# Routed rows of a mixture of experts in 16 blocks of 256 rows and 7 half blocks of 128, in place of 23 blocks of 256

## The chip, the cores and the metric

The kernel runs on one core of a Trainium2 chip. The metric is the device time of one execution in microseconds, as the median of several. Engines are called TensorE (PE; PEld is its weight load), VectorE (DVE), ScalarE (ACT), GpSimd (POOL) and SyncE (SP, which here only issues transfers).

## The reference

One transformer layer on x of 4 x 512 tokens, 256 wide, in float32: an attention part (16 heads, 4 key/value heads, 128 wide), then a mixture of experts. Only the second is changed:

```python
xt = layernorm(x).reshape(2048, 256)
scores = sigmoid(xt @ w_router.T)                 # 8 experts
topk_w, topk_i = top_k(scores, 2)
topk_w = topk_w / sum(topk_w)
comb[t, topk_i[t]] += topk_w[t]
gate = silu(einsum('th,eih->tei', xt, wg)); up = einsum('th,eih->tei', xt, wu)   # i = 640
out = einsum('te,teh->th', comb, einsum('tei,ehi->teh', gate * up, wd))
out += the same with the 2 shared experts (sg, su, sd), unweighted
x = x + out
```

Each token goes to 2 of 8 experts, so there are 4096 routed rows, spread over the experts as the data has it.

## The kernel before

The program has two parts: attention (to about 636 us) and the experts. The second runs through 16 shared blocks of 256 rows (8 for each shared expert) and then 23 routed blocks of 256 rows. While the first shared blocks run, VectorE works out from the router's scores which row of `slots_dram` each of the 4096 routed rows goes to (`count_blocks`, `first_slots`, `second_slots`), and which expert owns which block (`block_owners`); GpSimd scatters the rows. Each expert's rows start at a multiple of 256, so 16 blocks would do for 4096 rows if they were even, and 7 more cover the remainders. All 23 are computed, whatever the data; unused rows are zeros and are added to rows of the output that are cut off.

All products are made of three matmuls of type float32r: each operand is split in a high part (ScalarE, a copy, `high`) and a low part (VectorE, a subtraction, `low`), and lo x hi, hi x lo and hi x hi are summed (`product`, lines 1411 to 1414).

A block n is:

- `turn`: 4 transposes of the 256 x 256 rows into the PSUM bank `xt`, from where ScalarE makes `xT_hi` and VectorE `xT_lo`.
- `gate_up` for three pairs of 128-wide slices of the 640 inner columns (2, 2 and 1 slices): weights are stationary (128 x 128), x moves (256 columns); 24, 24 and 12 matmuls into the banks `gu`.
- `silu` (ScalarE), `times_up` (VectorE, gate x up), `h_high` and `h_low`, pair by pair.
- `down` by the same pairs: h is stationary, the down weights move (256 columns); 12, 12 and 6 matmuls into `dn0` and `dn1`.
- `results`: VectorE scales each 128 rows by their weight in `meta` into `y`, and GpSimd adds them to `out` by an indirect transfer with addition.

The weights of all experts lie in `resident`. Since a routed block has an expert that only the data tells, its weights are split anew for each block, in five pieces (3 of 1024 columns, one of 512 and one of 256) into one single buffer `ew_hi`/`ew_lo`, each piece as soon as the block before has used it (`piece_high`, `piece_low`). Each engine reads the expert's number from the table `owner` (`expert_of`, a register load).

The order of the work is written out by hand on each engine in a function `work(n, ...)`, and the engines meet only at semaphores. On TensorE block n is: gate_up pair 1, turn of n + 1, down pair 0, gate_up pair 2, down pair 1, gate_up pair 0 of n + 1, down pair 2. VectorE's order is: times_up 1, h_low 1, piece 0 of n + 1, `xT_lo` of n + 1, the last piece of n, times_up 2, piece 1, h_low 2, pieces 2 and 3, times_up 0 of n + 1, results of n, h_low 0 of n + 1. The routed blocks are a loop of two blocks; SyncE loads the rows of block n + 2 once n + 1 is turned, and `meta` of a block once the adds of the one before have landed.

## Time and profile before

| | |
|---|---|
| median of 3 runs | 1115.44 us (1115.02 to 1115.58) |
| profiled execution | 1117.38 us, its span 1115.6 us |
| mean granted TensorE clock | 0.979 |
| TensorE busy | 1043.4 us (94%) |
| TensorE weight load | 959.7 us (86%) |
| VectorE busy | 773.2 us (69%) |
| ScalarE busy | 680.1 us (61%) |
| GpSimd busy | 399.6 us (36%) |

The profile page gives busy time, the span in 40 slices, the transfer queues, the chain of work that ended last, and the costliest groups of instructions. The rows below come from the views behind it: instructions in order of time ("start, us, engine, line, op, tiles", where a bracket tells how long the engine sat idle before and what released it), busy times in stretches, the chain in order of time, and the queues. A busy TensorE is not one at its peak: matmuls overlap, so start to start is the measure of their pace. PEclk is the granted clock as a share of 2.4 GHz.

### The profile page before, as it was taken

The page shows a single profiled execution, that of the slowest core. Times are in us where ns is not written, and L with a number is a line of the kernel's source. Part 1 is how long each engine was busy: PE and PEld are TensorE (multiplying, and loading weights), DVE is VectorE, ACT ScalarE, POOL GpSimd, SP SyncE. Part 2 cuts the span into 40 slices and gives each one's busy share as a digit, 9 for nine tenths or more (in the row PEclk, how much of TensorE's full clock was granted, in tenths as well). Part 3 has the DMA queues.
Part 4 walks back from the last instruction along what each step waited for, and adds up shares of the span by engine and source line. Part 5 has one row for each costly group of instructions (what it writes and reads, how often), then busy time and mean ns, then how long its engine had stood idle before and what let it go on. Part 6 is the DMA issues. An engine that isn't in the chain of part 4 may idle for free. (4 is left out here: it accounts for less than half of the span.)

```text
span 1115.6 us, 21863 instructions
## 1 busy us (share of the span) xinstructions
PE 1043.4 (94%) x7360; PEld 959.7 (86%) x7360; DVE 773.2 (69%) x2123; ACT 680.1 (61%) x1439; POOL 399.6 (36%) x485
## 2 busy tenths in 40 slices
PE   6799999999999999999996589999999999999995
PEld 5689888898888888888985469999999999999995
DVE  6777776787667877768775256435446878787874
ACT  6777667776677776677774152334336666666663
POOL 2545544545444455445544000730000232222222
PEclk9899999999999999999998889999999999999998
DMA  9600000000000000000000155973231333232332
GB/s 282 160 1 16 4 12 15 16 16 1 15 15 16 1 16 15 1 16 15 11 11 10 49 216 197 309 277 123 85 127 51 48 47 47 47 47 48 48 48 29
DMA packets 54856, 69.93 MB, mean 63 GB/s; under 512 B 10496, under 2 KB 50944, under 8 KB 53504
## 3 DMA queue, kind: packets, MB, share of 16 engines
q1 hardware_dynamic: 46624, 58.64, 17.0%
q0 software_dynamic: 8160, 10.38, 6.1%
q8 instruction: 40, 0.66, 0.2%
q14 instruction: 32, 0.26, 0.1%
HBM read 43.74 MB, written 25.26 MB: 62 GB/s over the span
## 5 line engine op out<-in xcount | busy, mean ns | idle before, releaser
L261 POOL TENSOR_TENSOR probs<-probs,rinv 128x256 f32<-128x256 f32 (+3 forms) x252 | 176.1, 730 | 180.9 <-DVE rinv L532 180.9
L1412 PE MATMUL gu<-xT_hi,ew_lo 128*128 128x256 f32 x780 | 220.6, 283 | 4.6 <-issue 2.6
L1414 PE MATMUL gu<-xT_hi,ew_hi 128*128 128x256 f32 x780 | 217.6, 279 | 0.0
L1413 PE MATMUL gu<-xT_lo,ew_hi 128*128 128x256 f32 x780 | 217.4, 279 | 0.0
L1062 POOL DMA_INDIRECT out<-y,meta x46 | 71.7, 1559 | 301.1 <-DVE y L1353 294.1
L508 DVE CUSTOM_DVE_ANT_0 probs<-scores,mask 128x256 f32<-128x256 f32 (+3 forms) x252 | 118.9, 489 | 76.8 <-issue 76.7
L340 ACT ACTIVATE probs<-probs,nbias,rq 128x256 f32<-128x256 f32 (+3 forms) x252 | 163.8, 652 | 0.0
L1412 PEld LDWEIGHTS gu<-xT_hi,ew_lo 128*128 128x128 f32 x780 | 147.5, 189 | 9.3 <-issue 9.3
L1413 PEld LDWEIGHTS gu<-xT_lo,ew_hi 128*128 128x128 f32 x780 | 147.5, 189 | 0.0
L1414 PEld LDWEIGHTS gu<-xT_hi,ew_hi 128*128 128x128 f32 x780 | 147.4, 189 | 0.0
L1103 ACT ACTIVATE h<-gu 128x512 f32<-128x512 f32 (+1 forms) x117 | 61.5, 526 | 138.2 <-PE gu L1414 138.2
L1209 DVE TENSOR_TENSOR h<-gu,h 128x512 f32<-128x512 f32 (+1 forms) x117 | 70.2, 600 | 98.9 <-ACT h L1103 95.5
L1181 DVE TENSOR_TENSOR ew_lo<-resident,ew_hi 128x1024 fp32r<-128x1024 f32 (+2 forms) x125 | 118.5, 950 | 0.1
L423 DVE TENSOR_TENSOR pT_lo<-flip,pT_hi 128x512 fp32r<-128x512 f32 x160 | 103.9, 681 | 19.5 <-ACT pT_hi L346 19.3
L244 POOL TENSOR_TENSOR rq<-ssq,power 128x4 f32<-128x4 f32 x80 | 82.2, 1028 | 98.1 <-DVE ssq L517 98.1
L1412 PE MATMUL dn<-ew_hi,h_lo 128*128 128x256 f32 x390 | 113.3, 291 | 2.8 <-DVE h_lo L1181 2.7
L1413 PE MATMUL dn<-ew_lo,h_hi 128*128 128x256 f32 x390 | 109.4, 281 | 0.0
L1414 PE MATMUL dn<-ew_hi,h_hi 128*128 128x256 f32 x390 | 109.3, 280 | 0.0
L1075 ACT ACTIVATE h_hi<-h 128x512 fp32r<-128x512 f32 (+1 forms) x117 | 65.4, 559 | 70.3 <-DVE h L1209 70.3
L346 ACT ACTIVATE pT_hi<-flip 128x512 fp32r<-128x512 f32 x160 | 88.7, 594 | 24.8 <-PE flip L702 24.3
L1075 ACT ACTIVATE ew_hi<-resident 128x1024 fp32r (+5 forms) x125 | 101.8, 834 | 0.0
L702 PE MATMUL flip<-ident,probs 128*128 128x128 f32 x636 | 88.5, 278 | 13.6 <-DVE pT_lo L423 9.9
(182 smaller groups left out, 2704.8 us busy)
## 6 DMA issues: line engine op xcount, KB each, us to landing
resident<-experts SPq DMA_DIRECT2D x10, 1920.0 KB, 9.0
slots_dram<-rows_out SPq DMA_DIRECT2D x2, 3047.5 KB, 23.9
xb<-slots_dram SPq DMA_DIRECT2D x23, 256.0 KB, 2.8
xb<-x2n_dram SPq DMA_DIRECT2D x16, 256.0 KB, 4.7
out<-y SPq DMA_DIRECT2D x16, 256.0 KB, 2.2
x_tok<-x SPq DMA_DIRECT2D x16, 128.0 KB, 2.4
probs<-Wq SPq DMA_DIRECT2D x8, 256.0 KB, 6.0
wo_raw<-Wo SPq DMA_DIRECT2D x4, 512.0 KB, 8.3
```

The lines of the kernel that those rows point to most:

```text
L244: pool.tensor_tensor(rq[:, slot, :], ssq[:, slot, :], power[:, :], ALU.pow).then_inc(s_rms, 1)
L261: pool.tensor_tensor(row, row, scale, ALU.mult).then_inc(s_probs, 1)
L340: nc.scalar.activation(row, row, ACT.Exp, bias=nbias[:, u, h:h + 1], scale=rq[:, s % KV, h:h + 1], accum_out=rowsum[:, u, h:h + 1]).then_i ...
L346: nc.scalar.activation(pT_hi[:, j, :], flip[t % 2][:, :], ACT.Copy).then_inc(s_pT_hi, 1)
L423: nc.vector.tensor_tensor(out_, src, f32(high_), ALU.subtract).then_inc(sem_, 1)
L508: nc.vector.tensor_tensor_reduce(out=probs_of(s, h), in0=scores[p % 2][:, 0:n_keys], in1=mask[:, SEQ - n_keys:SEQ], scale=1.0, scalar=-3.0 ...
L702: last = nc.tensor.transpose(flip[t % 2][:, h * P:(h + 1) * P], probs_of(s, h)[:, j * P:(j + 1) * P], ident[:, :])
L1075: nc.scalar.activation(out_, src, ACT.Copy).then_inc(s, 1)
L1181: nc.vector.tensor_tensor(out_, src, f32(hi), ALU.subtract).then_inc(s, 1)
L1412: nc.tensor.matmul(out_, a_lo, b_hi, start=first, stop=False)
L1413: nc.tensor.matmul(out_, a_hi, b_lo, start=False, stop=False)
L1414: return nc.tensor.matmul(out_, a_hi, b_hi, start=False, stop=last)
```

## The change

Routed rows are laid out in 16 whole blocks of 256 and 7 half blocks of 128. An expert's remainder of up to 128 rows takes a single tile of 128, counted from the end of `slots_dram`; so 39 tiles of 128 rows are computed instead of 46. The order is: two whole blocks, then seven times whole, whole, half. The last block is a half. Loops over routed blocks are gone: the code of every block is written out, with `full_work` and `half_work` on each engine.

In a half block x is stationary (128 x 128) and the gate and up weights move: 6 matmuls of 512 columns for pair 0, 6 for pair 1, 6 of 256 columns for pair 2. For that the packing of the weights has the two 128-row halves of the hidden width outermost within a pair (`pack_experts`). The result has rows on partitions, so gate x up (`half_h`) is turned by 5 transposes (`half_flip`) into free halves of `dn0`, `dn1` and `gu4`, split (`turned_high`, `turned_low`), and multiplied by the down weights in 15 matmuls of 256 columns into `xt` (`half_down`). The down weights of a half block have buffers of their own (`wd_hi`, `wd_lo`), laid over memory that is free once the rows have been scattered. The half's down product is done inside the next whole block.

`meta` of all 39 tiles is loaded at once, `y` has four tiles, and GpSimd waits for the adds of the block before by their semaphore.

```diff
+FULL = TOP * BATCH * SEQ // ROWS
+HALVES = EXPERTS - 1
+BLOCKS = FULL + HALVES
+SLOT_TILES = FULL * BT + HALVES
...
+ORDER = list(range(FULL - 2 * HALVES))
+for i in range(HALVES):
+    ORDER += [len(ORDER) - i, len(ORDER) - i + 1, FULL + i]
...
+def pieces_in(n):
+    if is_half(n):
+        return [(n + 1, 0), (n + 1, 1), (n, "down"), (n + 1, 2)] if n + 1 < END else [(n, "down")]
+    if is_half(n + 1):
+        return [(n + 1, 0), (n, LAST_PIECE), (n + 1, 1), (n + 1, 2)] + ([(n + 2, 3)] if n + 2 < END else [])
+    return [(n + 1, 0), (n, LAST_PIECE), (n + 1, 1), (n + 1, 2), (n + 1, 3)]
...
-        parts.append(both.transpose(0, 3, 1, 2, 4).reshape(e, P, 2 * KT * count * P))
+        parts.append(both.transpose(0, 3, 2, 1, 4).reshape(e, P, 2 * KT * count * P))
...
+        over = [("wd_hi", [P, IT * HID], F32R), ("wd_lo", [P, IT * HID], F32R), ("hT_hi", [P, IT, P], F32R),
+                ("hT_lo", [P, IT, P], F32R), ("half_h", [P, IT * P], F32)]
...
-            load_meta(0)
-            with sp.Fori(0, BLOCKS - 2) as at:
-                sp.wait_ge(s_turned, at + ROUTED + 2)
-                load_rows(at + 2, 2)
-                sp.wait_ge(s_added, 32 * at + 32)
-                load_meta(at + 1)
-            sp.wait_ge(s_added, 32 * (BLOCKS - 1))
-            load_meta(BLOCKS - 1)
+            load_meta()
+            for n in range(ROUTED + 2, END):
+                sp.wait_ge(s_turned, n)
+                if is_half(n):
+                    load_half(half_no(n))
+                else:
+                    load_rows(owner_of(n), 2)
...
-            def add_rows(at):
-                pool.wait_ge(s_meta, 16 * at + 16)
-                pool.wait_ge(s_y, at * BT + ROUTED * BT + RING2 + BT)
-                pool.sem_inc(s_waited, 1)
-                for a in range(BT):
+            def add_rows(n):
+                before_ = tiles_before(n)
+                pool.wait_ge(s_added, 16 * before_)
+                for a in range(1 if is_half(n) else BT):
+                    c = before_ + a
+                    pool.wait_ge(s_y, ROUTED * BT + RING2 + c + 1)
                     pool.indirect_dma_start(
                         out=out, out_offset=bass.IndirectOffsetOnAxis(
-                            ap=meta[:, a, EXPERTS:META].bitcast(mybir.dt.int32), axis=0),
-                        in_=y[:, a, :], in_offset=None, compute_op=ALU.add).then_inc(s_added, 16)
-            pool.wait_ge(s_owner, 1)
-            with pool.Fori(0, BLOCKS - 1) as at:
-                add_rows(at)
-            add_rows(BLOCKS - 1)
+                            ap=meta[:, slot_tile(n) + a, EXPERTS:META].bitcast(mybir.dt.int32), axis=0),
+                        in_=y[:, c % (2 * BT), :], in_offset=None, compute_op=ALU.add).then_inc(s_added, 16)
+            pool.wait_ge(s_meta, 16)
+            for n in range(ROUTED, END):
+                add_rows(n)
...
+            def half_work(n, mine, nxt):
+                if nxt is None:
+                    down_piece(n, mine)
+                    half_silu(n, 1)
+                    half_silu(n, 2)
+                    turned_high(n)
+                    return
+                next_turn_high(n + 1)
+                gate_piece(n + 1, nxt, 0)
+                half_silu(n, 1)
+                gate_piece(n + 1, nxt, 1)
+                half_silu(n, 2)
+                down_piece(n, mine)
+                silu(n + 1, 0)
+                turned_high(n)
+                h_high(n + 1, 0)
+                gate_piece(n + 1, nxt, 2)
...
+                sum_lower(wholes_at, wholes)
+                sum_lower(singles_at, singles)
+                step(nc.vector.tensor_scalar(limit[:, :], wholes[:, :], float(ROWS), None, ALU.mult))
...
+                step(nc.vector.tensor_tensor(tmp[:, :, :], place[:, :, :], over_t(limit[:, :]), ALU.is_lt))
+                step(nc.vector.tensor_tensor(tmp[:, :, :], tmp[:, :, :], over_t(jump[:, :]), ALU.mult))
+                step(nc.vector.tensor_tensor(place[:, :, :], place[:, :, :], over_t(shift[:, :]), ALU.add))
+                step(nc.vector.tensor_tensor(place[:, :, :], place[:, :, :], tmp[:, :, :], ALU.add))
...
+            def scaled(n, a, from_, mine):
+                c = tiles_before(n) + a
+                if c >= 2 * BT:
+                    user = [m for m in range(ROUTED, END) if tiles_before(m) <= c - 2 * BT][-1]
+                    dve.wait_ge(s_added, 16 * tiles_before(user + 1))
+                nc.vector.tensor_scalar(y[:, c % (2 * BT), :], from_[:, 0:HID],
+                                        meta[:, slot_tile(n) + a, bass.ds(mine, 1)], None, ALU.mult).then_inc(s_y, 1)
...
+            def full_work(n, before_, mine, nxt, after):
+                times_up(n, 1)
+                h_low(n, 1)
+                routed_low(n + 1, 0, nxt)
+                if is_half(n - 1):
+                    half_results(n - 1, before_)
+                    routed_low(n, LAST, mine)
+                    next_turn_low(n + 1)
+                else:
+                    next_turn_low(n + 1)
+                    routed_low(n, LAST, mine)
+                times_up(n, 2)
+                routed_low(n + 1, 1, nxt)
+                h_low(n, 2)
+                routed_low(n + 1, 2, nxt)
+                if is_half(n + 1):
+                    if n + 2 < END:
+                        routed_low(n + 2, 3, after)
+                    half_times_up(n + 1, 0)
+                else:
+                    routed_low(n + 1, 3, nxt)
+                    times_up(n + 1, 0)
+                    results(n, 2, mine)
+                    h_low(n + 1, 0)
+            def half_work(n, before_, mine, nxt):
+                if nxt is None:
+                    down_low(n, mine)
+                    results(n - 1, 2, before_)
+                    half_times_up(n, 1)
+                    half_times_up(n, 2)
+                    turned_low(n)
+                    half_results(n, mine)
+                    return
+                next_turn_low(n + 1)
+                routed_low(n + 1, 0, nxt)
+                results(n - 1, 2, before_)
+                half_times_up(n, 1)
+                routed_low(n + 1, 1, nxt)
+                half_times_up(n, 2)
+                down_low(n, mine)
+                times_up(n + 1, 0)
+                turned_low(n)
+                h_low(n + 1, 0)
+                routed_low(n + 1, 2, nxt)
...
+            def half_gate_up(n, pair):
+                pe.wait_ge(s_mul, n * NP + pair + 1)
+                to = gu[2 * pair][:, 0:2 * PAIRS[pair][1] * P]
+                for k in range(KT):
+                    last = product(to, xT_hi[:, n % 2, k, 0:P], xT_lo[:, n % 2, k, 0:P], *half_weights(pair, k),
+                                   k == 0, k == KT - 1)
+                last.then_inc(s_gu, 1)
...
+            def half_flip(n):
+                pe.wait_ge(s_mul, n * NP + NP + RING3)
+                if half_no(n):
+                    pe.wait_ge(s_hT, half_no(n) * len(HALF_HT))
+                for to, first, count_ in HALF_HT:
+                    for j in range(count_):
+                        c = (first + j) * P
+                        last = nc.tensor.transpose(to[:, j * P:(j + 1) * P], half_h[:, c:c + P], eye[:, :])
+                    last.then_inc(s_flip, 1)
+            def half_down(n):
+                pe.wait_ge(s_w, PIECE_NO[n, "down"])
+                pe.wait_ge(s_xT, n + 2 if n + 1 < END else n + 1)
+                pe.wait_ge(s_hT, (half_no(n) + 1) * len(HALF_HT))
+                for kt in range(IT):
+                    cols = slice(kt * HID, (kt + 1) * HID)
+                    last = product(xt[:, 0:HID], hT_hi[:, kt, :], hT_lo[:, kt, :], wd_hi[:, cols], wd_lo[:, cols],
+                                   kt == 0, kt == IT - 1)
+                last.then_inc(s_dn, 1)
+            def full_work(n):
+                routed_gate_up(n, 1)
+                if is_half(n - 1):
+                    half_down(n - 1)
+                else:
+                    next_turn(n + 1)
+                routed_down(n, 0)
+                if is_half(n - 1):
+                    pe.wait_ge(s_y, ROUTED * BT + RING2 + tiles_before(n))
+                    next_turn(n + 1)
+                routed_gate_up(n, 2)
+                routed_down(n, 1)
+                routed_gate_up(n + 1, 0)
+                if is_half(n + 1) and n + 2 < END:
+                    next_turn(n + 2)
+                routed_down(n, 2)
+            def half_work(n):
+                routed_gate_up(n, 1)
+                routed_gate_up(n, 2)
+                if n + 1 < END:
+                    routed_gate_up(n + 1, 0)
+                half_flip(n)
+                if n + 1 == END:
+                    half_down(n)
```

What moves on VectorE, at three places. (ISA rows are waits or register moves; `half_h` is gate x up of a half block, `wd` its down weights.)

Before, the end of a routed block and the start of the next on VectorE: product, results, remainder, and the owner loads.

```order
L1209 TENSOR_TENSOR h<-gu,h 128x512 [waits e_silu]
L1347 ISA [waits e_dn]
L1353 ISA [waits e_meta]
L1353 TENSOR_SCALAR y<-dn,meta 128x256
L1353 ISA
L1353 TENSOR_SCALAR y<-dn,meta 128x256
L1181 TENSOR_TENSOR h_lo<-h,h_hi 128x512 [waits e_h_hi]
L1389 TENSOR_LOAD owner
L1389 ISA x3
L1389 TENSOR_LOAD owner
L1389 ISA x2
```

Now, in a half block C on VectorE, between the product of its first pair and the first weight piece but one of the next whole block:

```order
L1598 TENSOR_TENSOR half_h<-gu,half_h 128x256 [waits e_silu]
L1587 TENSOR_LOAD owner
L1587 ISA x2
L1344 TENSOR_TENSOR xT_lo<-xt,xT_hi 128x512 [waits e_xT_hi]
L1344 ISA [waits e_w_hi]
L1344 TENSOR_TENSOR ew_lo<-resident,ew_hi 128x1024
L1535 ISA [waits e_added,e_dn]
L1535 TENSOR_SCALAR y<-dn,meta 128x256
L1535 ISA [waits e_added]
L1535 TENSOR_SCALAR y<-dn,meta 128x256
L1598 TENSOR_TENSOR half_h<-gu,half_h 128x256 [waits e_silu]
L1344 ISA [waits e_w_hi]
```

The register load stands behind the half's first product, and `xT_lo` and piece 0 of the next block come ahead of the results of the block before the half.

Before, the first half of a block on VectorE, from the product of pair 1 to the last piece:

```order
L1209 TENSOR_TENSOR h<-gu,h 128x512 [waits e_silu]
L1181 TENSOR_TENSOR h_lo<-h,h_hi 128x512 [waits e_h_hi]
L1218 ISA
L1181 ISA [waits e_w_hi]
L1181 TENSOR_TENSOR ew_lo<-resident,ew_hi 128x1024
L1203 REGISTER_ALU
L1181 TENSOR_TENSOR xT_lo<-xt,xT_hi 128x512 [waits e_xT_hi]
L1218 REGISTER_ALU
L1181 ISA [waits e_w_hi]
L1181 TENSOR_TENSOR ew_lo<-resident,ew_hi 128x256
```

Now, the same in a whole block that follows a half:

```order
L1373 TENSOR_TENSOR h<-gu,h 128x512 [waits e_silu]
L1344 TENSOR_TENSOR h_lo<-h,h_hi 128x512 [waits e_h_hi]
L1344 ISA [waits e_w_hi]
L1344 TENSOR_TENSOR ew_lo<-resident,ew_hi 128x1024
L1535 ISA [waits e_added,e_dn]
L1535 TENSOR_SCALAR y<-xt,meta 128x256
L1344 ISA [waits e_w_hi]
L1344 TENSOR_TENSOR ew_lo<-resident,ew_hi 128x256
L1344 TENSOR_TENSOR xT_lo<-xt,xT_hi 128x512 [waits e_xT_hi]
L1373 TENSOR_TENSOR h<-gu,h 128x256 [waits e_silu]
L1344 ISA [waits e_w_hi]
```

The result of the half (`y<-xt`) and the last piece now stand ahead of `xT_lo`.

Before, the arithmetic for the slots on VectorE, ahead of the product of pair 1 of shared block 2:

```order
L1305 TENSOR_TENSOR grid<-lower,blocks 128x64 [waits e_rt]
L1307 TENSOR_REDUCE begin<-grid 128x8 [waits e_rt]
L1309 SCALAR_TENSOR_TENSOR place<-begin,place 128x128 [waits e_rt]
L1301 TENSOR_TENSOR tmp<-first_of,place 128x128 [waits e_rt]
L1302 TENSOR_REDUCE slot_f<-tmp 128x16 [waits e_rt]
L1209 TENSOR_TENSOR h<-gu,h 128x512 [waits e_silu,e_rt]
```

Now, the last eleven steps of it ahead of that product's row:

```order
L1467 TENSOR_TENSOR grid<-lower,singles 128x64 [waits e_rt]
L1469 TENSOR_REDUCE singles_at<-grid 128x8 [waits e_rt]
L1487 TENSOR_SCALAR limit<-wholes 128x8 [waits e_rt]
L1488 TENSOR_SCALAR shift<-singles_at 128x8 [waits e_rt]
L1490 TENSOR_TENSOR shift<-shift,limit 128x8 [waits e_rt]
L1491 SCALAR_TENSOR_TENSOR jump<-wholes_at,shift 128x8 [waits e_rt]
L1493 TENSOR_TENSOR tmp<-place,limit 128x128 [waits e_rt]
L1494 TENSOR_TENSOR tmp<-tmp,jump 128x128 [waits e_rt]
L1495 TENSOR_TENSOR place<-place,shift 128x128 [waits e_rt]
L1496 TENSOR_TENSOR place<-place,tmp 128x128 [waits e_rt]
L1480 TENSOR_TENSOR tmp<-first_of,place 128x128 [waits e_rt]
```

Four small sums and four passes over 128 elements stand where one pass stood. On TensorE the half's 15 down matmuls come between gate_up pair 1 and down pair 0 of the whole block after it, and the turn of the block after that, which writes the same bank `xt`, comes behind down pair 0 and waits for VectorE's result of the half.

## Rows read from the trace of the kernel before

**Rows 1.** a routed stretch: length, busy us per engine, clock, transfers

```profile
920.00:980.00 60.00, 59.53 (x503) 58.35 (x503) 48.97 (x76) 39.43 (x67) 16.72 (x11) 1.00 0.33 49
```

**Rows 2.** TensorE in order of time, one block: start, us, engine, line

```profile
951.73 0.60 PE L1464 MATMUL xt<-eye,xb 128*128 128x128 f32 x4
...
954.91 0.28 PE L1412 MATMUL dn<-ew_hi,h_lo 128*128 128x256 f32 x1
...
956.59 0.38 PE L1412 MATMUL gu<-xT_hi,ew_lo 128*128 128x256 f32 x1
...
959.41 0.28 PE L1412 MATMUL dn<-ew_hi,h_lo 128*128 128x256 f32 x1
...
960.12 0.28 PE L1412 MATMUL gu<-xT_hi,ew_lo 128*128 128x256 f32 x1
...
962.96 0.27 PE L1464 MATMUL xt<-eye,xb 128*128 128x128 f32 x1
```

**Rows 3.** TensorE in order of time, first and last of six 512-column matmuls

```profile
102.65 0.40 PE L619 MATMUL shared<-w_hi,xnT_lo 128*128 128x512 f32 x1
...
103.81 0.39 PE L621 MATMUL shared<-w_hi,xnT_hi 128*128 128x512 f32 x1
```

**Rows 4.** VectorE in order of time, the same block

```profile
954.64 1.22 DVE L1181 TENSOR_TENSOR ew_lo<-resident,ew_hi 128x1024 fp32r<-128x1024 f32 x1
955.77 0.69 DVE L1181 TENSOR_TENSOR xT_lo<-xt,xT_hi 128x512 fp32r<-128x512 f32 x1
956.37 0.42 DVE L1181 TENSOR_TENSOR ew_lo<-resident,ew_hi 128x256 fp32r<-128x256 f32 x1
...
960.94 0.86 DVE L1353 TENSOR_SCALAR y<-dn,meta 128x256 f32<-128x256 f32 x2
...
963.79 0.69 DVE L1209 TENSOR_TENSOR h<-gu,h 128x512 f32<-128x512 f32 x1 [1.38 <-ACT h L1103]
```

**Rows 5.** ScalarE in order of time, the same block

```profile
959.61 0.60 ACT L1103 ACTIVATE h<-gu 128x512 f32<-128x512 f32 x1 [0.56 <-PE gu L1414]
...
963.65 1.05 ACT L1075 ACTIVATE ew_hi<-resident 128x1024 fp32r x1
```

**Rows 6.** chain in time order, owner loads ahead of the first routed block

```profile
850.14 0.33 DVEq L1389
...
850.87 0.31 DVEq L1389
```

**Rows 7.** queues, 1102.7 to 1105: packets, MB, share of 16 engines

```profile
q1 hardware_dynamic: 272, 0.01, 8.4%
```

**Rows 8.** VectorE and TensorE in order of time, shared blocks 1 and 2

```profile
688.82 0.17 DVE L1293 COPY total<-tmp 128x8 f32<-128x8 f32 x1
689.02 0.28 DVE L1294 TENSOR_TENSOR place<-place,tmp 128x120 f32<-128x120 f32 x1
689.34 0.22 DVE L1296 TENSOR_TENSOR grid<-total,edge 128x64 f32<-128x64 f32 x1
...
693.47 0.38 PE L1412 MATMUL dn<-ew_hi,h_lo 128*128 128x256 f32 x1 [0.79 <-DVE h_lo L1181]
```

**Rows 9.** TensorE idle behind a transfer, clock after it, wait at 853

```profile
726.84 0.74 PE L1464 MATMUL xt<-eye,xb 128*128 128x128 f32 x4 [2.47 <-DMA xb<-x2n_dram]
...
727.00:731.00 4.00, 4.00 (x23) 4.00 (x22) 0.80 (x2) 0.60 (x1) 2.94 (x4) 0.57 1.04 389
...
853.74 0.38 PE L1412 MATMUL dn<-ew_hi,h_lo 128*128 128x256 f32 x1 [1.43 <-DVE h_lo L1181]
```

**Rows 10.** chain, VectorE and POOL in time order, last two blocks

```profile
1095.54 0.88 DVE y L1353 x2
...
1099.07 3.73 DMA out<-y,meta
...
1104.94 0.88 DVE L1353 TENSOR_SCALAR y<-dn,meta 128x256 f32<-128x256 f32 x2 [2.70 <-DMA meta<-slots_dram]
...
1108.47 1.55 POOL L1062 DMA_INDIRECT out<-y,meta  x1 [0.31 <-issue]
```

More of the change, by code:

```diff
@@ L1479, in down @@
             def down(n, pair):
-                if pair == 0:
+                if pair == 0 and (not isinstance(n, int) or n < ROUTED):
                     pe.wait_ge(s_y, n * BT + BT)
-                pe.wait_ge(s_h, n * NP + pair + 1 + RING3)
+                pe.wait_ge(s_h, fulls_before(n) * NP + pair + 1 + RING3)
                 first, count_ = PAIRS[pair]
@@ L1543, in _ @@
             work(ROUTED - 1, 1, False, True)
-            with pe.Fori(0, (BLOCKS - 1) // 2) as m:
-                for j in range(2):
-                    work(m * 2 + ROUTED + j, j, True, True)
-            work(END - 1, 0, True, False, False)
+            for n in range(ROUTED, END):
+                if is_half(n):
+                    half_work(n)
+                else:
+                    full_work(n)
 def kernel(**inputs):
```

274 lines of the change are left out of this document (216 added, 58 removed).

## The prediction

> **What bounds the kernel now.** I read the busy shares by stretch first, then TensorE's order of time over one routed block, then VectorE's and ScalarE's beside it, and last the chain and the waits at the three places that the change touches. In the routed stage TensorE has matmuls in 59.53 of 60 us, VectorE 48.97, ScalarE 39.43, at a granted clock of 1.00 [rows 1]. A whole block repeats every 962.96 - 951.73 = 11.23 us [rows 2]. Its parts, start to start: 4 transposes, 12 down and 12 gate/up matmuls 3.18; 12 down matmuls with a gap behind them 1.68; 24 gate/up 2.82, so 0.1175 each, and by that 0.36 for the transposes; 6 down 0.71; 24 gate/up 2.84 [rows 2]. The gap is about 0.28 us, and what ends it is VectorE: `xT_lo` starts at 955.77 and takes 0.69, so it ends at 956.46, and the next gate/up, which reads it, starts at 956.59 [rows 2, 4]. So TensorE's own work is 10.95 of 11.23 us, and VectorE is already just late once a block. A VectorE instruction of 1024 columns takes 1.22, one of 512 takes 0.69, one of 256 takes 0.42, and the next one starts 0.08 to 0.09 before that end (1.13, 0.60 start to start; two results 0.86 together) [rows 4]. ScalarE: 1.05 for 1024 columns, 0.60 for a silu of 512; a silu starts 0.20 after TensorE has gone on to its next group (959.61 against 959.41) [rows 2, 5].
>
> **The change on TensorE.** A half block turns the product round: x is stationary, the weights move. Gate/up becomes 12 matmuls of 512 columns and 6 of 256 instead of 60 of 256; 5 transposes turn h; down is 15 of 256 instead of 30; 2 transposes instead of 4. A 512-column matmul with 128 stationary columns repeats every (103.81 - 102.65)/5 = 0.232 [rows 3]. Sum: 12 x 0.232 + 6 x 0.1175 + 15 x 0.1175 + 7 x 0.09 = 5.9 us against 10.95, about 5 us a half, 35 us for seven, if nothing else waited.
>
> **What VectorE keeps.** A half still splits all 3840 weight columns. Its list is xT_lo of the next whole 0.69, pieces 1.22 + 1.22 + 0.69, down weights of 1280 columns 1.22 + 256/0.96 ns = 1.49, products 0.42 + 0.42 + 0.28, turned h 0.42 + 0.42 + 0.28, the next block's product and remainder 2 x 0.69, the two results before it 0.86: 9.4 us of work in a slot where TensorE needs 5.9. A pair of wholes and a half is 27.7 us of VectorE's durations (39 instructions, so about 24.5 by their spacing) beside 27.8 of TensorE's work. So a triple is worked out by walking it, not by adding one engine.
>
> **The walk of a triple A (whole, after a half), B (whole), C (half)**, from the start of A's second gate/up; DVE and ACT durations as above, 256 columns on ACT put at 0.4 like VectorE's, hand-over between them 0.04, to TensorE 0.10.
> - A: gate/up ends 2.83, the half's down product 4.59, own first down product 6.03. ACT silu 3.03 to 3.63, DVE product to 4.36, ACT piece 0 first and then h_hi to 5.09, DVE h_lo to 5.82, piece 0 to 6.96, only then the half's result, to 7.34. TensorE cannot overwrite `xt` before it: the turn starts at 7.44, an idle stretch of 1.41 us that no row of before has in a steady block. The rest follows without a wait: 9.15, 10.59, 13.41, and A ends at 14.12.
> - B: gate/up 16.95, turn 17.15, down 18.59, gate/up 19.95; h_lo lands 19.96, so down 20.06 to 21.5; the half's first product needs xT_lo at 21.42, so 21.52 to 22.9; turn 23.25; the last down waits for h_lo at 23.55, so 23.65 to 24.36.
> - C: gate/up 25.74 and 26.44. From 19.3 on VectorE has no gap: piece 3 of the next whole to 25.29, product, xT_lo to 26.2, piece 0 to 27.35. TensorE waits for that piece and starts the next gate/up at 27.45 (idle 1.0), ends 30.27, flips to 30.7; the flips' products and piece 1 are done at 29.8 and 29.6. Next A starts at 30.7.
> VectorE's backlog then ends (piece 2, about 3.1 after that start) before the next product is due at 3.67, so 30.7 repeats.
>
> **One owner load per block.** Each block now reads one register from `owner` instead of two, but in C it stands inside VectorE's gapless stretch. Two such loads start at 850.14 and 850.87, so one is 0.73 [rows 6]. It is exposed between 0 and 0.73: in the steady block two of them (1.46) fit in the 1.38 us in which VectorE sat idle before 963.79 [rows 4], so they run partly under the instruction before. I take 0.3. Triple: 31.0 us, against 3 x 11.23 = 33.69.
>
> **Sum of the routed stage.** The first triple has no half before it: A costs 11.23, not 14.12, so the triple 28.1, a gain of 5.6. Five middle ones: 5 x 2.7 = 13.5. The last: by the same walk, without a next block's pieces, B's results are ready 27.0 after its start and the half's at 32.1. An add lands 6.4 after its block's results (1096.4 to 1102.8, [rows 10]), and the half's add must wait for B's, so it is issued at 33.5; from the last issue to the end are 1115.6 - 1108.5 = 7.1, so 40.6. Before, the third block from the end began at 960.12 + 10 x 11.23 = 1072.4, so 43.2. Gain 2.6. Together 21.7. Against it one more owner load at the first routed block, where VectorE's loads stand on the chain behind the last store's landing [rows 6]: 0.6 net of the loop's own set-up.
>
> **The added slot arithmetic.** Ahead of the product of shared block 2 VectorE does 14 of these small steps more and one less: start to start 0.20 on 8 elements (688.82 to 689.02) for six of them, 0.32 on 120 (689.02 to 689.34) for three, and between the two, 0.26, for four on 64: 3.2 us [rows 8]. There it is not covered: TensorE already waits 0.79 for the h_lo behind it (693.47) [rows 8]. So +3.2, and the idle grows to about 4.0. After an idle of 2.47 us that ended at 726.84 the clock fell to its 1.2 GHz level: from 727 to 731 the mean grant was 0.57, so 4 x 0.43 = 1.7 us were lost [rows 9]. After one of 1.43 (853.74) the blocks went on at 11.23, so at 1.00 [rows 1, 9]. So I add 1.7 us, and take off 0.5 for the transfers behind, which get ahead meanwhile: 4.4, bounds 2.5 and 6. The 1.16 us more in `block_owners` falls ahead of a wait for a load and is put at nothing (0.5 if not).
>
> **Rows of slots and meta.** One load of 4992 runs of 36 bytes replaces 23 loads of 256. In the window of one such load 272 packets held 8.4% of 16 engines for 2.3 us: 11.4 ns each [rows 7]. 4992/16 x 11.4 ns = 3.6, with the 1.9 of a small one 5.4 us; it is issued about 848.3 and first needed at 859.9, so it is hidden; the two-tile transfers of rows behind it have 10 us too. What it can save is the one visible wait, 2.70 us at 1104.94 [rows 10], and that is inside the last triple's gain. The Trainium skill (DMA: Bandwidth & Descriptors, Rules for kernel authors) says to coalesce many small transfers, since under 64 KB one pays mostly overhead. By that rule alone 22 loads of 1.9 us, some 42 us, would go; the trace disagrees that they were paid, as all but the last lay beside other work.
>
> **Total.** 21.7 - 0.6 - 4.4 = 16.7. The profiled execution took 1117.38 (span 1115.6); 1117.4 - 16.7 = 1100.7, and the median of the runs was 1.94 lower than it: 1098.7 us.
>
> **Rivals.**
> 1. VectorE alone sets the triple: its next instruction starts at the printed end, not 0.08 before, over the 17 of the gapless stretch (+1.4), and the load is wholly exposed (+0.4). Triple 32.8; gain 5.6 - 1.8 + 5 x 0.9 + 1.0 = 9.3, less 5.0: 1111. For it: more of its instructions now wait on two semaphores. Against: the spacing in [rows 4].
> 2. The clock falls in every A. If the wait before the turn is 2.4 us or more instead of 1.41, it is like the 2.47 that was followed by the lower level [rows 9]: 1.0 more of waiting and about 1.7 at 1.2 GHz, six times. Triple 33.7 to 33.9: gain 5.6 - 1.0 + 0 = 4.6, less 5.0, so 1116, slower than before. Decided by that one wait. For it: the walk puts it 1 us from the point; against: 1.43 left the clock alone.
> 3. TensorE sets the pace: VectorE's pieces run ahead and no wait is left. Triple 28: gain 7.4 + 28 + 5 - 5 = 35, so 1080. Against: the half's result stands behind three VectorE steps in A, whatever their speed.
> 4. The load of meta is late. If all 1.9 us of a small load were its 16 packets per engine, 312 would take 37 us, land at 885, and hold VectorE's first result and TensorE for 25: 1123. The 11.4 ns speak against it.
> 5. That fewer rows are computed is certain from the code; no rival there.
>
> **Chances.** Forecast 0.62, rival 1 0.16, rival 2 0.09, rival 3 0.04, rival 4 0.02, the rest (0.07) a smaller mishap of several us. The forecast's own range is 1093 to 1105 (owner load 0 to 0.73 in five triples, -1.5 and +2.2; slot arithmetic -1.9 and +1.6; half a microsecond of walk error a triple, 3 either way). With rival 1 inside and part of 2, the range is 1090 to 1113. A difference of 0.2% (2.2 us) is what the runs can tell from none. Faster 0.86, same 0.04, slower 0.10.
>
> **What would show it.** Whole blocks in the first stretch still 11.2 us apart; a triple of 31.0; TensorE idle about 1.4 before the turn behind each half's down product, released by VectorE's result, and about 1.0 before the gate/up that follows a half; VectorE with hardly a gap from the middle of B into the next A; granted clock 1.00 there; an idle of about 4 us near 693 with the clock low after it; meta landing in 5 to 6 us. The prediction is wrong if the triple is outside 30 to 32.3, if the idle stands at another place, or if the shared stage grows by more than 6 us.

## The result and the profile after

| | before | after |
|---|---|---|
| median of 9 runs each | 1115.44 us (1111.25 to 1117.65) | 1106.48 us (1104.46 to 1110.09) |
| ratio | | 0.9931, interval 0.9918 to 0.9945 |
| span of the profiled execution | 1115.6 us | 1105.4 us |
| forecast | | 1098.7 us (1090 to 1113) |

The kernel became faster, by 0.7%: 9.0 us between the medians and 7.7 us by the ratio, about half of the 16.7 us forecast. From turn to turn of TensorE (the four transposes ahead of each block), the profiled executions compare as follows.

| stretch | before | after | difference | forecast |
|---|---|---|---|---|
| start to the first turn | 654.2 | 652.1 | -2.1 (code unchanged; 651.3 to 654.4 over all profiled runs here) | 0 |
| first turn to turn 18 (shared blocks) | 194.8 | 204.9 | +10.1 | +4.4 |
| turn 18 to the end (routed blocks) | 266.6 | 248.4 | -18.2 | -21.7 + 0.6 |

First the triple: a whole block A after a half, a whole block B, and a half block C. On TensorE in order of time (start, us, engine, line, operation, tiles; a bracket is idle time and its releaser) these are the half's down product, the first down product, three turns of one triple, and the first turn of the next.

```profile
972.88 0.28 PE L1695 MATMUL xt<-wd_hi,hT_lo 128*128 128x256 f32 x1
...
974.65 0.28 PE L1695 MATMUL dn<-ew_hi,h_lo 128*128 128x256 f32 x1
...
977.45 0.66 PE L1816 MATMUL xt<-eye,xb 128*128 128x128 f32 x4 [1.21 <-DVE y L1535]
...
987.31 0.38 PE L1816 MATMUL xt<-eye,xb 128*128 128x128 f32 x2
...
993.32 0.60 PE L1816 MATMUL xt<-eye,xb 128*128 128x128 f32 x4
...
1008.82 0.66 PE L1816 MATMUL xt<-eye,xb 128*128 128x128 f32 x4 [1.21 <-DVE y L1535]
```

The last row is 15.50 after the one above it, so a triple is 9.86 + 6.01 + 15.50 = 31.37 us, where three wholes took 33.69 [rows 2]. All of TensorE's waits in the steady routed stretch, 866 to 1090 (total us, times, longest):

```profile
PE xt L1816 <- DVE y L1535: 7.3, 6, 1.2
PE gu L1695 <- DVE ew_lo L1344: 4.6, 6, 0.8
PE dn L1695 <- DVE h_lo L1344: 0.6, 1, 0.6
```

They stand where the walk put them: the turn waits for the half's result (1.2, forecast 1.41), the gate/up behind a half waits for piece 0 (0.8, forecast 1.0). The stretch that answers to [rows 1] shows clock 1.00 and a TensorE that now idles 4 us of 60:

```profile
920.00:980.00 60.00, 55.81 (x436) 53.46 (x435) 48.33 (x78) 37.31 (x67) 17.72 (x10) 1.00 0.26 43
```

VectorE ahead of that turn, and in the half where the owner load stands:

```profile
975.17 0.69 DVE L1344 TENSOR_TENSOR h_lo<-h,h_hi 128x512 fp32r<-128x512 f32 x1 [0.77 <-ACT h_hi L1165]
975.78 1.22 DVE L1344 TENSOR_TENSOR ew_lo<-resident,ew_hi 128x1024 fp32r<-128x1024 f32 x1
976.91 0.48 DVE L1535 TENSOR_SCALAR y<-xt,meta 128x256 f32<-128x256 f32 x1
...
995.65 0.42 DVE L1598 TENSOR_TENSOR half_h<-gu,half_h 128x256 f32<-128x256 f32 x1
995.98 0.68 DVE L1344 TENSOR_TENSOR xT_lo<-xt,xT_hi 128x512 fp32r<-128x512 f32 x1
```

and the owner load (L1587) in the chain of work in order of time:

```profile
994.51 0.46 DVE ew_lo L1344
995.00 0.19 DVEq L1587
```

The result of the half stands behind h_lo and the 1.22 us of piece 0. From 995.65 to 995.98 is 0.33, the usual spacing of a 256-column step. The owner load stands between these two in the program, but the trace has it at 995.00, beside the 1024-column piece that VectorE works on from 994.51 to 995.73: it costs nothing there.

The slot arithmetic, VectorE's first and last step, the product behind it, and TensorE in order of time [rows 8]:

```profile
687.24 0.16 DVE L1457 COPY total<-tmp 128x8 f32<-128x8 f32 x1
...
692.67 0.28 DVE L1481 TENSOR_REDUCE slot_f<-tmp 128x16 f32<-128x128 f32 x1
692.99 0.69 DVE L1373 TENSOR_TENSOR h<-gu,h 128x512 f32<-128x512 f32 x1
...
695.12 0.58 PE L1695 MATMUL dn<-ew_hi,h_lo 128*128 128x256 f32 x1 [3.71 <-DVE h_lo L1344]
```

and the clock behind it, in windows (the number ahead of the DMA share):

```profile
694.00:696.00 2.00, 0.88 (x4) 0.88 (x5) 1.62 (x3) 1.10 (x3) 0.00 (x0) 0.50 0.57 216
696.00:698.00 2.00, 2.00 (x11) 2.00 (x11) 1.09 (x4) 0.42 (x1) 0.00 (x0) 0.50 0.00 0
698.00:700.00 2.00, 2.00 (x12) 2.00 (x11) 0.00 (x0) 0.00 (x0) 1.69 (x2) 0.50 0.13 47
700.00:702.00 2.00, 2.00 (x16) 2.00 (x16) 0.00 (x0) 0.00 (x0) 1.47 (x2) 0.82 0.25 89
```

The idle is 3.71 (0.79 before), and from 695.12 to 702 the clock loses 4.88 x 0.5 + 2 x 0.18 = 2.8 us.

What I had not foreseen is in blocks whose code did not change. A steady shared block on TensorE, before (each row is the first of its group: 24 gate/up, the turn, 12 down, 24 gate/up, 6 down, and the first gate/up of the next block):

```profile
758.64 0.28 PE L1412 MATMUL gu<-xT_hi,ew_lo 128*128 128x256 f32 x1
...
761.47 0.60 PE L1464 MATMUL xt<-eye,xb 128*128 128x128 f32 x4
...
764.74 0.28 PE L1412 MATMUL dn<-ew_hi,h_lo 128*128 128x256 f32 x1
...
766.11 0.28 PE L1412 MATMUL gu<-xT_hi,ew_lo 128*128 128x256 f32 x1
...
768.83 0.28 PE L1412 MATMUL dn<-ew_hi,h_lo 128*128 128x256 f32 x1
...
769.54 0.28 PE L1412 MATMUL gu<-xT_hi,ew_lo 128*128 128x256 f32 x1
```

and after:

```profile
775.34 0.28 PE L1695 MATMUL gu<-xT_hi,ew_lo 128*128 128x256 f32 x1
...
778.22 0.60 PE L1747 MATMUL xt<-eye,xb 128*128 128x128 f32 x4
...
781.53 0.28 PE L1695 MATMUL dn<-ew_hi,h_lo 128*128 128x256 f32 x1
...
782.98 0.28 PE L1695 MATMUL gu<-xT_hi,ew_lo 128*128 128x256 f32 x1
...
785.86 0.28 PE L1695 MATMUL dn<-ew_hi,h_lo 128*128 128x256 f32 x1
...
786.58 0.28 PE L1695 MATMUL gu<-xT_hi,ew_lo 128*128 128x256 f32 x1
```

The two groups of 24 gate/up take 2.83 and 2.72 before, 2.88 and 2.88 after; 12 down 1.37 and 1.45; the block 10.90 and 11.24. There is no idle and the clock is 1.00 in both. The duration printed for one matmul is 0.28 in all: only start to start shows it.

### The profile page after: what moved, and what is told of

Its sections match the earlier page's. It is cut to its first block and busy times, and to the rows that moved or that the text cites. A ratio compares the mean times of both kernels' runs of the same rounds, so it can differ in the third digit from the quotient of the medians.

```text
span 1105.4 us, 19971 instructions
## 1 busy us (share of the span) xinstructions
PE 1021.5 (92%) x6982; PEld 933.2 (84%) x6982; DVE 761.9 (69%) x2126; ACT 666.2 (60%) x1431; POOL 396.2 (36%) x482
## 5 line engine op out<-in xcount | busy, mean ns | idle before, releaser
L1695 PE MATMUL gu<-xT_hi,ew_lo 128*128 128x256 f32 x640 | 184.5, 288 | 7.3 <-DVE ew_lo L1344 4.6
L1696 PE MATMUL gu<-xT_lo,ew_hi 128*128 128x256 f32 x640 | 182.3, 285 | 0.0
L1697 PE MATMUL gu<-xT_hi,ew_hi 128*128 128x256 f32 x640 | 182.3, 285 | 0.0
L1695 PEld LDWEIGHTS gu<-xT_hi,ew_lo 128*128 128x128 f32 x640 | 124.0, 194 | 9.1 <-DVE ew_lo L1344 5.8
L1696 PEld LDWEIGHTS gu<-xT_lo,ew_hi 128*128 128x128 f32 x640 | 124.1, 194 | 0.0
L1697 PEld LDWEIGHTS gu<-xT_hi,ew_hi 128*128 128x128 f32 x640 | 124.0, 194 | 0.0
L1695 PE MATMUL dn<-ew_hi,h_lo 128*128 128x256 f32 x320 | 95.1, 297 | 7.5 <-DVE h_lo L1344 6.8
L622 PE MATMUL scores<-kT_hi,qT_lo 128*128 128x128 f32 (+3 forms) x256 | 88.8, 347 | 8.2 <-DVE rowmax L511 5.1
L1696 PE MATMUL dn<-ew_lo,h_hi 128*128 128x256 f32 x320 | 91.4, 286 | 0.0
L1697 PE MATMUL dn<-ew_hi,h_hi 128*128 128x256 f32 x320 | 91.3, 285 | 0.0
```

Source lines behind the costliest of these rows:

```text
L622: nc.tensor.matmul(out_, a_lo, b_hi, start=first, stop=False)
L1695: nc.tensor.matmul(out_, a_lo, b_hi, start=first, stop=False)
L1696: nc.tensor.matmul(out_, a_hi, b_lo, start=False, stop=False)
L1697: return nc.tensor.matmul(out_, a_hi, b_hi, start=False, stop=last)
```

## The experiments

All kernels were run beside the kernel before; where an interval is given the times are medians of four to nine runs, otherwise of one. The changed kernel was not run again in these rounds, in which the median of the kernel before moved between 1113.8 and 1115.4 us, so a difference from "after" is good to one or two us. "Block" is a steady shared block, "triple" whole, whole, half.

| kernel | time | ratio to before | block | triple |
|---|---|---|---|---|
| before | 1115.4 | | 10.91 | |
| after | 1106.48 | 0.9931 | 11.23 | 31.37 |
| b_order | 1122.95 | 1.0088 (1.0065 to 1.0111) | 11.23 | |
| b_pack | 1118.32 | one run | 10.91 | |
| b_pad_w | 1114.84 | one run | 10.85 | |
| a_pad | 1107.23 | 0.9946 (0.9926 to 0.9965) | 11.23 | 31.35 |
| a_ew | 1108.39 | 0.9941 (0.9920 to 0.9962) | 11.23 | 31.37 |
| a_slots | 1099.05 | 0.9864 (0.9843 to 0.9885) | 11.23 | 31.33 |
| a_res | 1099.94 | 0.9873 (0.9852 to 0.9895) | 11.23 | 30.22 |
| a_all | 1090.50 | 0.9789 (0.9767 to 0.9810) | 11.23 | 30.24 |
| a_gap64 | 1099.97 | 0.9865 (0.9843 to 0.9888) | 10.91 | 30.98 |
| a_gap128 | 1106.45 | one run | 11.12 | 31.20 |
| b_gap448 | 1122.41 | one run | 11.23 | |
| best | 1084.34 | 0.9737 (0.9717 to 0.9756) | 10.91 | 29.85 |
| a_gapx | 1104.63 | one run | 11.08 | 31.13 |
| a_gaph | 1107.72 | one run | 11.14 | 31.32 |
| a_gapw | 1101.90 | one run | 11.07 | 31.14 |

### Is it memory placement, the packing, or alignment?

The change puts `x_all` and six router tables, 16,960 + 3,072 bytes per partition, ahead of `resident`, so everything behind moves. b_order makes that move alone in the kernel before:

```diff
+        x_all = sb("x_all", [P, TILES, WIDE])
+        score, first_of, second_of = sb("score", TE), sb("first_of", TE), sb("second_of", TE)
+        tmp, count, place = sb("tmp", TE), sb("count", TE), sb("place", TE)
         resident = sb("resident", [P, EXPERTS, WCOLS])
```

> The kernel before with one edit: x_all and the six small router tables stand ahead of resident and of ew_hi/ew_lo in the on-chip memory, as in the changed kernel (20032 bytes per partition, an odd multiple of 64); no instruction changes. Question: the changed kernel's shared blocks, whose code did not change, repeat every 11.24 us against 10.91. Theory P (where the weights lie sets TensorE's pace): shared blocks repeat every 11.2 us, 24 gate/up matmuls take 2.88 instead of 2.72 to 2.83, whole routed blocks 11.35, time +7 to +10 us, so about 1123. Rival K (the order of the packed weights): 10.91, 1115. Rival V (a difference between runs): 10.91 here, or 11.24 in some runs of the kernel before as well.

The block went to 11.23 and the whole routed block to 11.43: the kernel before becomes 0.9% slower with not one instruction changed.

b_pack takes over only the new order of the packed weights:

```diff
-        parts.append(both.transpose(0, 3, 1, 2, 4).reshape(e, P, 2 * KT * count * P))
+        parts.append(both.transpose(0, 3, 2, 1, 4).reshape(e, P, 2 * KT * count * P))
```

> The kernel before with one edit: within each pair the packed weights have the hidden half outermost (k, which, m instead of which, k, m) and gate_up reads them so; everything lies where it lay. Theory P (place of the buffers): shared blocks stay at 10.91 us, time 1115. Rival K (order of the packed weights): shared blocks 11.24, time 1122 to 1125.

The shared block stays at 10.91, the routed ones alternate between 11.21 and 11.33: 0.06 a block on average, about 1.2 us in all. The packing is not the cause of the 0.32. (Its single time is 3.1 above the highest of the nine runs beside it; what the alternation does not explain of that is open.)

b_pad_w and a_pad put 64 unused bytes ahead of `resident`, in the kernel before and in the changed one, which shifts all that follows together:

```diff
+        pad = sb("pad", [P, 16])
         resident = sb("resident", [P, EXPERTS, WCOLS])
```

> The kernel before with one edit: an unused buffer of 64 bytes per partition ahead of resident, so that the weights and everything behind them lie 64 bytes higher (weights from a multiple of 128 to an odd multiple of 64; xT, h the other way). Theory P64 (it is the alignment of the stationary or moving weights to 128 bytes): shared blocks 11.24 us, 1122. Rival P-far (it is which region of the memory, by thousands of bytes, not 64): 10.91, 1115.

> The changed kernel with one edit: an unused buffer of 64 bytes per partition ahead of resident, so the weights lie at a multiple of 128 again. Theory P64: shared blocks 10.91 us, whole routed blocks 11.22, a triple 31.0 (it was 31.36); 16 shared blocks give back about 5 us and the routed stage 2 to 3, so about 1099. Rivals P-far and K: shared blocks 11.24, 1106.

Neither block changed by more than 0.06, so the 0.32 does not go by absolute 64-byte alignment. It is not without effect, though: in b_pad_w the first 24 gate/up take 2.72, the next 24 take 2.83 and the 12 down 1.42, where the kernel before has 2.83, 2.72 and 1.37. In a_pad no group changed.

### The weights' place, the slot arithmetic, the half's result

a_ew puts the split weights ahead of the whole ones, 122,880 bytes lower:

```diff
-        resident = sb("resident", [P, EXPERTS, WCOLS])
         w_hi, w_lo = sb("ew_hi", [P, WCOLS], F32R), sb("ew_lo", [P, WCOLS], F32R)
+        resident = sb("resident", [P, EXPERTS, WCOLS])
```

> The changed kernel with the buffers ew_hi and ew_lo placed ahead of resident, so that they lie some 130 KB below xT and h, and no instruction moved. Theory P1 (what slows TensorE is that the stationary or moving operands of one matmul, ew_* and xT_*, h_*, lie too near each other or in one region): whole routed blocks from 11.37 back to 11.2 us, triple 31.0, so about 5 x 0.35 + 3 x 0.15 in the routed part, 2 to 3 us; and, since the shared blocks use ew_* too, 11.23 back to 10.91 over 16 blocks, 5 us: in all 5 to 7 less, about 1100. Rival P2 (it is the place of the shared weights, of resident or of the accumulated rows that counts, and not that of ew_*): shared blocks stay at 11.23 and the time at 1106.5.

The block and the triple did not change, and theory P1 fell: nearness or region is not it. What this shift keeps, being a multiple of 1,024, became the next theory.

a_slots spreads the slot arithmetic:

```diff
-            work(1, 1, 0, None, None, begin_=take_ranks, middle=sum_tiles, last=count_blocks)
-            work(2, 0, 0, None, None, begin_=first_slots, middle=second_slots, last=block_owners)
+            work(1, 1, 0, None, None, begin_=take_ranks, middle=sum_tiles)
+            work(2, 0, 0, None, None, middle=count_blocks)
+            work(3, 1, 0, None, None, middle=slot_sums)
+            work(4, 0, 0, None, None, middle=first_slots)
+            work(5, 1, 0, None, None, middle=second_slots)
+            work(6, 0, 0, None, None, middle=block_owners)
```

> The changed kernel with the slot arithmetic spread over the middles of shared blocks 2 to 6, one part each, in place of nearly all in block 2. Theory S (these small steps stand on the path, and the stall behind them costs low clock): the block of 17.64 us becomes about 12, no stretch of clock 0.50 after 694, time 5 to 6 us less, about 1101. Rival: the same steps cost the same wherever they stand, since VectorE has no room in these blocks: 2 to 3 us less at most, as only the low clock goes. The scatter starts some 45 us later, about 735, and is done before its rows are loaded at about 830; if it is not, the first routed block starts late.

7.4 us less. The block of 17.64 became 11.24, and the three behind it, 12.05, 13.98 and 12.73, became 11.23 each: the scatter of the rows now starts at 728 in place of 698, and the turn that waited 2.6 us for its rows, until 731.61, waits no longer. That part I had not expected; that scatter and weight loads had crowded out the rows is my reading of the transfer share below, and no run isolates it (1.5 us of such a wait came back at 743.64 in best). In the profiled runs the shared stretch became 11.1 us shorter and the end of the routed part 1.1 longer; the medians differ by 7.4. The scatter was in time for the first routed block. In windows:

```profile
690.00:700.00 10.00, 10.00 (x86) 10.00 (x85) 5.79 (x16) 3.27 (x7) 0.00 (x0) 1.00 0.60 234
720.00:730.00 10.00, 10.00 (x86) 10.00 (x85) 4.82 (x11) 3.34 (x7) 1.37 (x2) 1.00 0.75 275
```

In the changed kernel the first of these stretches had clock 0.69 and the second a transfer share of 0.97:

```profile
690.00:700.00 10.00, 6.29 (x35) 6.09 (x35) 6.02 (x19) 1.80 (x4) 1.69 (x2) 0.69 0.51 211
720.00:730.00 10.00, 9.03 (x76) 8.82 (x74) 4.35 (x9) 2.93 (x6) 7.57 (x9) 1.00 0.97 337
```

a_res moves one instruction on VectorE, in a whole block after a half:

```diff
-                routed_low(n + 1, 0, nxt)
                 if is_half(n - 1):
                     half_results(n - 1, before_)
+                    routed_low(n + 1, 0, nxt)
```

> The changed kernel with VectorE's result of the half ahead of piece 0 of the next block, in each whole block after a half (one instruction of 0.42 us moved ahead of one of 1.22). Forecast's walk: TensorE's idle before the turn in A, 1.2 us now, falls to about 0.2; what follows is that piece 0 and xT_lo of the next block end as before, so a triple of 31.36 becomes 30.3 and six of them give 6 us: about 1100.5. Rival V (VectorE sets the pace of a triple by its gapless stretch in C, rival 1 of the prediction in part): the wait in A goes but comes back in C in front of the next gate/up, triple 31.3, time unchanged within 1.5 us.

6.5 us less, and the triple went from 31.37 to 30.22, by 1.15, which is about the wait removed. The turn's row has gone from the waits of that stretch and nothing took its place:

```profile
PE gu L1696 <- DVE ew_lo L1344: 4.6, 6, 0.8
PE dn L1696 <- DVE h_lo L1344: 0.5, 1, 0.5
```

Rival V fell: A had slack behind the turn for piece 0, and the wait in C stayed at 0.8.

> The three edits together: ew_* ahead of resident, slot arithmetic spread, result of the half ahead of piece 0. If each gives what its theory says (6, 6, 6) and they add, about 1088 to 1090, 2.3% below the kernel before. If the placement is not what counts and VectorE sets the triple, only the slot arithmetic is left: about 1101.

1090.5: 16.0 less than after, where the two edits that gave something make 13.9 apart. They add, within the one or two us that such differences are good to.

### Address bits

In bytes from `ew_hi` to `xT_hi`: 49,728 in the kernel before and b_pad_w (fast pace); 32,768 in after, a_pad and b_order, 155,648 in a_ew (slow pace). The slow ones are multiples of 1,024, the fast one 576 over. a_gap64 and a_gap128 add 64 and 128 unused bytes behind `ew_lo`, b_gap448 the same in the kernel before with 448:

```diff
         w_hi, w_lo = sb("ew_hi", [P, WCOLS], F32R), sb("ew_lo", [P, WCOLS], F32R)
+        gap = sb("gap", [P, 16])
```

> The changed kernel with 64 unused bytes per partition between ew_lo and xb, so that xT, h and what follows move up by 64 against the split weights, and nothing else. In the kernels with blocks of 11.23 us the distance from ew_hi to xT_hi is 32,768 bytes (155,648 with ew ahead of resident), which is a multiple of 1,024; in those with 10.91 it is 49,728, which is 576 over one. Theory D (a matmul's two operands, or an operand and what another engine uses, slow each other when their addresses agree in their low bits): shared blocks 10.91 instead of 11.23, routed whole blocks 11.2 instead of 11.37, triples about 31.0, time 5 to 7 us less, about 1100. Rival A (where the split weights lie in absolute terms counts): nothing changes, 11.23 and 1106.5.

> The same with 128 bytes in place of 64. If the pace goes by the address bits below 128 alone, blocks stay at 11.23 here while 64 bytes give 10.91; if by higher bits, 128 bytes give 10.91 as well. Rival A: 11.23.

> The kernel before with 448 unused bytes per partition between ew_lo and x_all, so that xT and h come to lie 50,176 bytes (49 x 1,024) behind ew_hi, resident and ew staying where they are. Theory D: shared blocks 11.23 instead of 10.91, whole routed blocks 11.4 instead of 11.21, about 8 to 10 us more than before, 1124. Rival A: 10.91 and 1115.

64 bytes of nothing make the changed kernel 6.5 us faster by the medians (7.4 by the ratios to the kernel before), and 448 make the kernel before 0.7% slower. One shared block of a_gap64, to set beside the two above:

```profile
773.45 0.28 PE L1696 MATMUL gu<-xT_hi,ew_lo 128*128 128x256 f32 x1
...
776.28 0.60 PE L1748 MATMUL xt<-eye,xb 128*128 128x128 f32 x4
...
779.55 0.28 PE L1696 MATMUL dn<-ew_hi,h_lo 128*128 128x256 f32 x1
...
780.92 0.28 PE L1696 MATMUL gu<-xT_hi,ew_lo 128*128 128x256 f32 x1
...
783.64 0.28 PE L1696 MATMUL dn<-ew_hi,h_lo 128*128 128x256 f32 x1
```

2.83, 1.37, 2.72: the rows of before to the hundredth. Absolute place of the split weights (rival A) is out as the cause of the 0.32, since in b_gap448 the weights stay where they were. 128 bytes give back a third (11.12), so most of it goes with an odd rather than an even multiple of 64, and some with higher bits, as far as the four distances tried show (0, 64, 128 and 576 over a multiple of 1,024).

a_gapx has a gap of 64 ahead of `xb` and another ahead of `h` (xT odd, h even), a_gaph only the second (xT even, h odd), a_gapw one between `ew_hi` and `ew_lo`:

```diff
+        gap_h = sb("gap_h", [P, 16])
         h = sb("h", [P, IT, ROWS])
```

> The changed kernel with 64 unused bytes ahead of xb and 64 more ahead of h: xT lies an odd multiple of 64 behind ew_hi, h, h_hi and h_lo an even one. Theory D1 (the two operands of a matmul meet): gate/up, which reads xT, goes back to its old pace (24 matmuls 2.72 to 2.83 us) and down, which reads h, stays at 1.44 for 12; shared block about 11.02. Theory D2 (reads of the weights meet what VectorE and ScalarE write): writes to xT are few and those to h many, so both groups stay slow, about 11.2.

> The mirror of it: 64 unused bytes ahead of h alone, so xT at a multiple of 1,024 behind ew_hi and h at an odd multiple of 64. Theory D1: gate/up stays at 2.88 for 24, down goes back to 1.37 to 1.42 for 12, block about 11.12. Theory D2: both groups go back together, about 10.95.

> The changed kernel with 64 unused bytes between ew_hi and ew_lo: xT and h lie at an odd multiple of 64 behind ew_hi and at an even one behind ew_lo. Theory D1: in each triple of products one of three pairs meets, so about a third of the loss stays, block 11.0. Theory D2: about half, 11.07, and no difference between groups can be told apart from that; the two runs above decide, this one measures the share.

One block of a_gapx, then one of a_gaph:

```profile
774.99 0.28 PE L1697 MATMUL gu<-xT_hi,ew_lo 128*128 128x256 f32 x1
...
777.82 0.60 PE L1749 MATMUL xt<-eye,xb 128*128 128x128 f32 x4
...
781.10 0.29 PE L1697 MATMUL dn<-ew_hi,h_lo 128*128 128x256 f32 x1
...
782.53 0.28 PE L1697 MATMUL gu<-xT_hi,ew_lo 128*128 128x256 f32 x1
...
785.36 0.28 PE L1697 MATMUL dn<-ew_hi,h_lo 128*128 128x256 f32 x1
```

```profile
776.83 0.28 PE L1696 MATMUL gu<-xT_hi,ew_lo 128*128 128x256 f32 x1
...
779.71 0.60 PE L1748 MATMUL xt<-eye,xb 128*128 128x128 f32 x4
...
782.97 0.28 PE L1696 MATMUL dn<-ew_hi,h_lo 128*128 128x256 f32 x1
...
784.38 0.28 PE L1696 MATMUL gu<-xT_hi,ew_lo 128*128 128x256 f32 x1
...
787.26 0.28 PE L1696 MATMUL dn<-ew_hi,h_lo 128*128 128x256 f32 x1
```

| group | after | a_gapx | a_gaph | a_gap64 |
|---|---|---|---|---|
| first 24 gate/up | 2.88 | 2.83 | 2.88 | 2.83 |
| 12 down | 1.45 | 1.43 | 1.41 | 1.37 |
| second 24 gate/up | 2.88 | 2.83 | 2.88 | 2.72 |

Gate/up moves with the address of xT, its own operand, and not with that of h alone; down moves more with that of h (0.04 against 0.02, and in a_gapx h also lies 128 over, which in a_gap128 gives the same 1.43). So the operands of a matmul are part of it (D1). D2, by which the groups move together, is out as the whole cause. But D1 alone is out too: 0.11 of the second gate/up and 0.04 of the down come back only when both are odd, the two gains (0.15 and 0.09 a block) make 0.24 of 0.32, and in a_gapw half of the loss stayed where I expected a third. The single matmuls of a_gapw speak for D1 in gate/up: over the 354 of them from 765 to 835, one that reads `ew_lo`, at a multiple of 1,024 from xT, is followed after 0.1205 on average, one that reads `ew_hi`, at an odd multiple of 64, after 0.116 to 0.117. They speak against it in down: there two of three matmuls read `ew_hi`, at an odd multiple of 64 from h, and 12 down still take 1.44. What meets what in the rest is open.

The Trainium skill (SBUF — State Buffer, SBUF: two separate sides) says that on the engines' side only the port pair that VectorE and GpSimd share makes anyone wait, and that TensorE never waits for another engine. Taken at its word, where the buffers lie would not matter to TensorE. Here 64 bytes moved the block from 11.23 to 10.91, without a wait and at clock 1.00 in both, and the measurement decides. In gate/up what moved it was the place of TensorE's own operands; whether VectorE's and ScalarE's use of h, which gate/up does not read, has a part in the rest no run here shows.

best is a_slots and a_res together, with a gap of 576 bytes:

> The changed kernel with three edits: the slot arithmetic spread over shared blocks 2 to 6, the result of the half ahead of piece 0, and a gap of 576 bytes between ew_lo and xb, so that xT lies 576 over a multiple of 1,024 behind ew_hi as in the kernel before. The first two without the gap took 1090.5 (with ew ahead of resident). Theory D: shared blocks 10.91, triple 29.9 or less, about 1083 to 1085. Rival A: 1090.5.

1084.34, 2.6% below the kernel before and 2.0% below the changed one, with the block at 10.91 and a triple of 6.03 + 14.27 + 9.55 = 29.85. It is faster than both kernels of this case.

## Why the prediction was wrong, step by step

**The step that failed: work whose code is unchanged keeps its pace.** The prediction read 0.1175 us per gate/up matmul and 10.95 us of TensorE's own work per block from [rows 2], used them for every group, and gave the shared blocks outside the slot arithmetic a difference of nothing. It followed the diff on each engine, but not where the buffers come to lie: the move of `x_all` and the tables takes the distance from the split weights to xT from 576 bytes over a multiple of 1,024 to a multiple of 1,024. That term was missing, and the prediction's own sign of error, a shared stage that grows by more than 6 us, came true with 10.1. In the shared blocks the term is 0.33 in each of some fifteen, 5.0 of the +10.1 (the profiled run of a_gap64 is only 4.2 shorter there; the block behind its wait for rows took 13.73 against 12.73); in the routed part 0.39 a triple (31.37 against 30.98), so 2.3 over six triples, and about 0.5 in the first three wholes: 2.8 of the 2.9 between -18.2 and the forecast's -21.1. (The routed part of a_gap64 was only 1.5 shorter than that of after, since its end, from the last turn behind a half on, took 34.9 us in the profiled run against 33.9. That end took 33.9 to 35.1 in the profiled runs of all variants of the changed kernel, with no relation to their pace.) a_gap64, the same program with the term removed, took 1099.97 (forecast 1098.7) with a triple of 30.98 (forecast 31.0). So the missing term is 6.5 us of a miss of 7.8. Part of the closeness of a_gap64 to the forecast is luck: beside it the kernel before took 1114.12, so its gain is 14.2 us of 16.7.

**The walk of the triple** was right: 31.37, both waits at the named places and 0.2 shorter than forecast, VectorE without a gap from 989.60 to beyond 1003. That the triple without the placement's cost (30.98 in a_gap64) meets the 31.0 is partly luck, since two small misses cancel: the owner load cost 0 rather than 0.3 (the lower end of its range), and the rest of the walk was short by as much.

**The last triple** took, from the start of A (7.44 ahead of the turn at 1071.54, by the walk) to the end, 41.3 us, against 40.6 forecast. The slower pace can be about half of that by the number of matmuls (an estimate), but the spread of this end over the profiled variants, 1.2 us, is larger.

**The first routed block:** VectorE's idle went from 3.14 to 3.67, 0.5, forecast 0.6.

**The slot arithmetic.** VectorE took from 687.24 to 692.99, 5.75 us against 2.52 before: +3.2, as forecast. The idle became 3.71 (forecast 4.0). The clock term was mis-sized: it took the 1.7 us that followed an idle of 2.47, and 2.8 followed one of 3.71. Together the four blocks from there grew by 6.4, 1.3 of that by the pace, so 5.1 against 4.4 forecast.

**meta** was issued at 856.0 (forecast about 848.3) and landed 5.5 us later, forecast 5.4; no one waited for it.

**The rivals.** Rival 1's time (1111) is nearer to the result than the forecast's, but its mechanism isn't there: VectorE's spacing stayed and the load was hidden. Rival 2's did not happen: the wait in A was 1.21, clock 1.00. Rivals 3 and 4 did not either. No rival held what occurred, and the 0.07 for "a smaller mishap" was too little for it.

## What to carry to other kernels

Before a change that adds or moves a buffer is priced, write down the distance between the operands of the main matmuls before and after: here 64 unused bytes were worth as much as a moved instruction. Compare start to start in blocks that the diff does not touch; if they differ with no idle and the same clock, look at the addresses. A result that frees a bank belongs ahead of a piece that is only needed a block later, and serial arithmetic belongs spread over blocks with room; each was worth some 7 us here.

## What was not expected of the hardware

- The pace of float32r matmuls with 256 columns depended on the distance from the split weights to xT and h: in groups of 24 gate/up 0.113 to 0.118 us start to start at an odd multiple of 64 bytes (before, a_gap64), 0.120 at a multiple of 1,024 (after, b_gap448); 12 down matmuls with h 128 bytes over one took 1.43, against 1.45 and 1.37. The duration printed for one matmul did not show it.
- A register load of 0.73 us start to start [rows 6] cost nothing where VectorE was busy: the trace has it at 995.00, beside a 1024-column piece, and the instructions that follow keep their spacing (0.33 start to start).
- After an idle of 3.71 us TensorE's clock stood at 1.2 GHz until about 700, and was back at 2.4 GHz in the window from 702.
